# State-space scans of a two-layer fusion model on one Trainium2 core: the sum over states handed from TensorE to accumulating transfers, and projections moved beside the scans

## The chip, the cores and the metric

The kernel runs on one core of a Trainium2 chip. A core has TensorE (PE, matrix products, with a weight load PEld), VectorE (DVE), ScalarE (ACT), GpSimd (POOL), SyncE (SP, which only starts transfers) and 16 DMA engines that all transfers share. The time is the device time of one execution in microseconds (us); lower is better. Three runs of the kernel before gave 1226.75, 1230.86 and 1232.93 us; the median is 1230.86.

## What is computed

Four batches of 512 tokens plus 77 text tokens (589 rows, 256 wide) go through: attention with 16 heads of 16 (image tokens alone), a selective state-space layer, a mixture of 14 experts (one per token), causal attention, and a mixture of 128 experts (two per token). The change touches the first two. Cut to them, the reference is:

```python
qkv = einsum('bysd,ed->byse', x, w_qkv) + b_qkv      # 16 heads of 16
attn = softmax(einsum('bhqd,bhkd->bhqk', q, k) / 4)
h = concat([einsum('bhqk,bhkd->bhqd', attn, v) @ w_out + b_out, txt])
u = layernorm(h)
delta = softplus(einsum('blr,dr->bld', dlow, dt_proj_w) + dt_proj_b)
def step(hs, (dt, b_t, c_t, u_t)):                   # over 589 tokens
    hs = exp(dt[..., None] * A) * hs + (dt * u_t)[..., None] * b_t[:, None, :]
    return hs, sum(hs * c_t[:, None, :], axis=-1)    # 16 states
h = h + y + u * D_skip
```

## The kernel before

Channels lie on the 128 partitions (256 channels are two chunks), tokens along the row. A scan stage of a batch has 16 steps, one for each state n. In a step VectorE does three operations over 128x1180: `drive` (L1552, dBu = dt·u times B_n, which a transfer has spread over the partitions, L453), `recurrence` (L1561, the scan over tokens with the decay dA that ScalarE computed in L1163 and L1164) and `output_gate` (L1569, hC = state times C_n). The sum over the 16 states is TensorE's: `add_state` (L720) multiplies each hC by the identity and accumulates in PSUM banks 5 to 7 ("tail"), on top of u·D_skip from `skip` (L656). After the last state ScalarE copies the sum out (`take_y`, L1185), TensorE turns it back to token rows (`turn_y`, L756) and VectorE adds it to the residual Hs (`add_y`, L1594), and then takes the statistics that the next layer wants (L1600, L1679 to L1684). hC and the states have two buffers each, so `output_gate` n waits until `add_state` n-2 is done.

The attention of the next batch runs beside the scan of a batch. It has two halves. `front(mb, nb)`: for each of 4 head groups of batch mb, project Q and K (L592; ScalarE takes them, L1118), score 4 query tiles (L614), take row maxima on VectorE (L1510, two instructions of 1024 columns for each of the 16 units) and subtract them; beside that TensorE and ScalarE prepare the scan of batch nb (normalise L1134, turn L633, project L640 and L647, softplus L1148 to L1155, `skip` L656). `back(eb, cb)`: 16 units of transposed scores (L698), exponentials on ScalarE (L1172) and weighted values (L711) of batch eb, one unit in each scan step of batch cb; behind the last step come the head turn (L728), values (L1578, L1581), their turn (L737), the output projection (L746), the residual (L1588) and the layer-norm moments (L1521 to L1529). The order is front(0, none), back(0, none), front(1, 0), back(1, 0), front(2, 1), back(2, 1), front(3, 2), back_ahead(3, 2), back(none, 3). `back_ahead` packs 8/5 attention units into each scan step of batch 2, so that the preparation of batch 3's scan also fits in it; `back(none, 3)` has routing work beside the last scan.

All order is written out by hand: five instruction streams with semaphores. POOL has nothing to issue before `late_in`, at about 620 us. SP issues in its own order: the spread loads (four slots; a slot is loaded again when `output_gate` is done with it), and after the scans the first four experts' weights (L494), the biases b2r (L496), and, once all scattered rows have landed (L498), the first token tiles (L505).

## Time and profile before

| | value |
|---|---|
| median of three runs | 1230.86 us |
| profiled execution, own time | 1231.21 us |
| its span | 1229.0 us |
| PE, DVE, ACT, POOL busy in the span | 984.0, 765.6, 444.3, 164.7 us |
| attention and scans (0 to 711 us) | front(0) to 73, back(0) to 129, front(1,0) to 193, back(1,0) to 289, front(2,1) to 350, back(2,1) to 447, front(3,2) to 513, back_ahead to 617, back(none,3) to 711 |
| after the scans | routing to 765, 14 experts to 880, causal attention to 1060, 128 experts to 1229 |

The span is one execution; 2.2 us of the execution's time lie outside it. Busy shares of the whole hide the stages: what ends last has to be read stage by stage. In a view of instructions the number in brackets is the idle time of the engine just ahead of an instruction and who ended it. TensorE's records are doubled for 32-bit operands (a product of two operands shows as two records), so "x8" of L614 is one unit of four products.

### The profile page before, as it was taken

The numbers are of one execution on the slowest core, as the hardware profiler recorded it, in microseconds if no ns is written. First come the engines' busy times: TensorE is split into PE (matmuls) and PEld (weight loads), VectorE is DVE, ScalarE is ACT, GpSimd is POOL, SyncE is SP. The second block draws the span as 40 slices with busy tenths as digits, with TensorE's granted clock in tenths as the row PEclk, the third lists the DMA queues.
The fourth block names the chain that finished last, engine by engine and source line by source line (L and its number), as shares of the span: only waits on it lengthen the run. The fifth ranks groups of instructions, "written<-read, shape, count | busy, mean of one in ns | idle before, by whom it ended". The sixth has DMA issues, their size and how long they took to land.

```text
span 1229.0 us, 14686 instructions
## 1 busy us (share of the span) xinstructions
PE 984.0 (80%) x4854; PEld 532.9 (43%) x4855; DVE 765.6 (62%) x1348; ACT 444.3 (36%) x819; POOL 164.7 (13%) x200
## 2 busy tenths in 40 slices
PE   7989897888988889899757554999578988629990
PEld 2333432234333243333435233999546655514440
DVE  4620579995799956897889971111256777842325
ACT  1046225753247622376364211443222332202220
POOL 1000000000000000000000042333200031256660
PEclk9789899998989988999878865999889999859995
DMA  3079521320213202022147515666430410229967
GB/s 100 1 218 279 189 82 57 119 80 1 82 40 118 97 1 82 1 99 99 53 133 236 185 54 197 211 198 193 162 152 1 187 43 5 78 58 332 397 228 252
DMA packets 75068, 156.59 MB, mean 127 GB/s; under 512 B 11306, under 2 KB 55549, under 8 KB 72832
## 3 DMA queue, kind: packets, MB, share of 16 engines
q1 hardware_dynamic: 67520, 148.11, 36.1%
q0 software_dynamic: 7488, 7.70, 1.9%
q8 instruction: 35, 0.57, 0.2%
q14 instruction: 25, 0.20, 0.1%
HBM read 124.88 MB, written 43.69 MB: 137 GB/s over the span
## 4 chain that ended last, share of the span: by engine, by line
PE 43%; DVE 29%; issue 15%; DMA 5%; POOL 4%; ACT 3%; POOLq 0%; SPq 0%; DVEq 0%; ACTq 0%
DVE hst L1561 10%; PE ps L614 8%; PE ps L592 5%; DVE hC L1569 5%; PE ps L698 4%; PE ps L1092 4%; PE ps L720 3%; PE ps L968 3%; DVE mxn L1510 3%; PE ps L711 2%; PE ps L1040 2%; POOL ys_dram L1468 2%; DMA xg<-xs_dram 2%; PE ps L1080 1%; PE ps L602 1%
## 5 line engine op out<-in xcount | busy, mean ns | idle before, releaser
L1510 DVE TENSOR_REDUCE mxn<-ps 128x2 f32<-128x1024 f32 x128 | 151.4, 1222 | 74.0 <-PE ps L614 73.6
L720 PE MATMUL ps<-hC,ident 128*128 128x512 f32 (+1 forms) x384 | 159.2, 556 | 43.7 <-DVE hC L1569 43.7
L1561 DVE TENSOR_TENSOR_SCAN hst<-dA,dBu 128x1180 f32<-128x1180 f32 x64 | 167.1, 2611 | 0.5
L1172 ACT ACTIVATE Ph<-ps 128x1024 f32<-128x1024 f32 x128 | 124.1, 1022 | 87.2 <-PE ps L698 87.2
L720 PEld LDWEIGHTS ps<-hC,ident 128*128 128x128 f32 x384 | 74.2, 207 | 149.4 <-issue 76.1
L614 PE MATMUL ps<-Kh,Qh 32*128 32x512 f32 x512 | 111.7, 697 | 17.7 <-DVE mxn L1510 15.4
L698 PE MATMUL ps<-Qh,Kh 32*128 32x512 f32 x512 | 96.6, 684 | 7.5 <-ACT Ph L1172 7.3
L1569 DVE TENSOR_TENSOR hC<-hst,bc 128x1180 f32<-128x1180 f32 x64 | 87.2, 1367 | 7.1 <-PE ps L720 7.1
L1552 DVE TENSOR_TENSOR dBu<-dtu,bc 128x1180 f32<-128x1180 f32 x64 | 88.1, 1381 | 1.5 <-DMA bc<-bc_dram 1.5
L1452 POOL COPY xa<-home 128x20 f32<-128x20 f32 x1 | 1.2, 1175 | 619.1 <-DMA home<-in_home 619.1
L1824 DVE TENSOR_TENSOR yo<-ps,b2r 128x256 f32<-128x256 f32 x32 | 13.6, 425 | 107.1 <-PE ps L891 107.1
L592 PE MATMUL ps<-xT,wqk 128*128 128x512 f32 x128 | 72.3, 699 | 6.5 <-DMA wqk<-in_wqk 5.6
L1092 PE MATMUL ps<-ring,xgT 128*64 128x256 f32 x512 | 70.9, 399 | 0.1
L711 PE MATMUL ps<-Ph,Vh 128*32 128x512 f32 x512 | 70.4, 623 | 0.2 <-ACT Ph L1172 0.2
L2081 DVE COPY yo<-ps 128x256 f32<-128x256 f32 x64 | 27.2, 425 | 66.3 <-PE ps L1092 66.3
L1499 POOL DMA_INDIRECT ys_dram<-yo,dest x64 | 62.2, 972 | 40.2 <-issue 23.3
L1163 ACT ACTIVATE dA<-delta,acol 128x590 f32<-128x590 f32 x64 | 50.4, 788 | 46.4 <-DVE hst L1561 45.9
L881 PEld LDWEIGHTS ps<-xgT,W 128*128 128x128 f32 x512 | 64.4, 198 | 3.4 <-ACT xgT L1291 1.8
L881 PE MATMUL ps<-xgT,W 128*128 128x128 f32 x512 | 65.0, 282 | 1.0 <-ACT xgT L1291 1.0
L614 PEld LDWEIGHTS ps<-Kh,Qh 32*128 32x128 f32 x512 | 33.1, 197 | 74.7 <-DVE mxn L1510 48.9
L1479 POOL DMA_INDIRECT xs_dram<-xa,to x40 | 39.5, 988 | 165.3 <-DVE to L1923 152.4
L891 PE MATMUL ps<-W,hidT 128*128 x256 | 60.4, 379 | 0.0
(256 smaller groups left out, 1357.9 us busy)
## 6 DMA issues: line engine op xcount, KB each, us to landing
bc<-bc_dram SPq DMA_DIRECT2D x64, 590.0 KB, 3.8
ring<-in_we SPq DMA_DIRECT2D x16, 2048.0 KB, 13.5
W<-in_w SPq DMA_DIRECT2D x46, 512.0 KB, 4.1
xs_dram<-zeros SPq DMA_DIRECT2D x1, 8224.0 KB, 46.5
xg<-xs_dram SPq DMA_DIRECT2D x16, 514.0 KB, 10.7
yg<-ys_dram SPq DMA_DIRECT2D x12, 640.0 KB, 7.9
ys_dram<-zeros SPq DMA_DIRECT2D x1, 5120.0 KB, 50.8
xs_dram<-zeros SPq DMA_DIRECT2D x1, 4112.0 KB, 19.0
```

The costliest lines, as they stand in the source:

```text
L592: m = nc.tensor.matmul(ps[:, bank, :], wqk[:, hg, which, c, :], xT[:, c, :], start=(c == 0), stop=(c == KC - 1))
L614: m = nc.tensor.matmul(ps[:, hh, :], Qh[HR * hh:HR * (hh + 1), hg, P * i:P * (i + 1)], Kh[HR * hh:HR * (hh + 1), hg, :], start=True, stop= ...
L698: m = nc.tensor.matmul(ps[:, hh, :], Kh[HR * hh:HR * (hh + 1), hg, P * j:P * (j + 1)], Qh[HR * hh:HR * (hh + 1), hg, :], start=True, stop= ...
L711: m = nc.tensor.matmul(ps[HR * hh:HR * (hh + 1), 4, :], Vh[:, j, 4 * hg + hh, :], Ph[:, n % 2, hh, :], start=(j == 0), stop=(j == QT - 1))
L720: m = nc.tensor.matmul(tail[:, lo:hi], ident[:, :], state[:, lo:hi], start=False, stop=(n == NS - 1), skip_group_check=True)
L881: m = nc.tensor.matmul(ps[:, 2 + u, P * f:P * (f + 1)], W1[:, v, c, P * f:P * (f + 1)], xgT[:, u, c, :], start=(c == 0), stop=(c == KC - 1))
L1092: t = nc.tensor.matmul(ps[CAP * k:CAP * (k + 1), 2 + j % 4, 0:D], xgT5[:, j % 2, c, CAP * k:CAP * (k + 1)], weights_of(g % PLACES)[:, 2 * ...
L1172: nc.scalar.activation(Ph[:, n % 2, 2 * g:2 * g + 2, :], ps[:, 2 * g:2 * g + 2, :], ACT.Exp, scale=float(HD) ** -0.5).then_inc(act_p, 1)
L1510: nc.vector.tensor_reduce(slots32(mxn[:, hg % 2, i, :])[:, 2 * g:2 * g + 2, HD], ps[:, 2 * g:2 * g + 2, :], AX.X, ALU.max, negate=True).th ...
L1552: nc.vector.tensor_tensor(dBu[:, k % 3, :, :], dtu[:, :, :], bc[:, k % SLOTS, 0:1, :].to_broadcast([P, KC, LP]), ALU.mult).then_inc(dve_dB ...
L1561: nc.vector.tensor_tensor_scan(hst[:, k % 2, :, :].rearrange("p c t -> p (c t)"), dA[:, k % 2, :, :].rearrange("p c t -> p (c t)"), dBu[:, ...
L1569: nc.vector.tensor_tensor(hC[:, k % 2, :, :], hst[:, k % 2, :, :], bc[:, k % SLOTS, 1:2, :].to_broadcast([P, KC, LP]), ALU.mult).then_inc( ...
```

## The change

For batches 0 to 2 the sum over states no longer passes through TensorE. `skip` closes its PSUM sum at once; `take_y` copies u·D_skip into yS at the start of the scan stage; each hC is then added by a transfer that POOL issues: even states are accumulated onto yS, odd states onto a new buffer yodd (state 1 is a plain copy). `output_gate` n now waits until transfer n-2 has landed. `turn_both` turns and adds both halves by 20 products with the identity, in `front` of the next batch (behind its second unit); `add_y` and the statistics follow there. Batch 3 keeps `add_state` on TensorE.

The Q and K projections of head groups 0 to 2 of the next batch (6 of 8) move from `front` into `back`, behind attention units 3, 4, 7, 8, 11 and 12; they use banks 5 and 6, which the scan no longer holds. `back_ahead` packs 16/9 units into a step; what prepares batch 3's scan comes one to two steps sooner and its transposes no longer stand between `add_state` calls. In the last scan stage `add_y` of batch 2 moves from step 0 to step 2 and the routing scales from 2 to 4. SP loads b2r right behind the last W2 weights, before the experts' first weights, and only two of the four first experts' weights before the row wait; the other two follow behind the first token tiles.

```diff
+    AHEAD = HG - 1
         def units_ahead(n):
-            return range(min(NU, 8 * n // 5), min(NU, 8 * (n + 1) // 5))
+            return range(min(NU, 16 * n // 9), min(NU, 16 * (n + 1) // 9))
...
+            q.dma_start(b2r[:, :, :].rearrange("p e d -> p (e d)"),
+                        A["b2"].rearrange("(o e) d -> o (e d)", o=1).to_broadcast([P, NE1 * D])).then_inc(b2_in, 16)
             q.wait_ge(dve_te0, 1)
             q.wait_ge(dve_slots, 2)
...
+            first_weights(0)
+            first_weights(1)
             q.wait_ge(rows_out, 16 * G)
...
+            def turn_both(b):
+                pe.wait_ge(y_even, 8 * NS * (b + 1))
+                pe.wait_ge(y_odd, 8 * NS * (b + 1))
+                if b + 2 < NB:
+                    pe.wait_ge(act_q, 2 * (HG * (b + 2) + AHEAD))
+                for i in range(NT):
+                    rows = P if i < QT else LP - S
+                    for c in range(KC):
+                        at = D * i + P * c
+                        nc.tensor.matmul(tail[0:rows, at:at + P], yS[:, c, P * i:P * i + rows], ident[:, :], start=True, stop=False)
+                        m = nc.tensor.matmul(tail[0:rows, at:at + P], yodd[:, c, P * i:P * i + rows], ident[:, :], start=False, stop=True)
+                m.then_inc(pe_yt, 1)
             def back(eb, cb):
                 for n in range(NS):
                     if eb is not None:
                         tscores(eb, n)
                         if n:
                             weighted(eb, n - 1)
+                        if n >= QT - 1 and (n - QT + 1) // QT < AHEAD and (n + 1) % QT < 2:
+                            project(eb + 1, (n - QT + 1) // QT, (n + 1) % QT, 5 + (n + 1) % QT)
...
-                    if cb is not None and n >= 2:
-                        add_state(cb, n - 2)
+                        if n >= 2:
+                            add_state(cb, n - 2)
...
+            def add_state(b, n):                       # on POOL
+                k = NS * b + n
+                y, landed = ((yS, y_even), (yodd, y_odd))[n % 2]
+                if n == 0:
+                    pool.wait_ge(act_ys, b + 1)
+                if b or n >= 2:
+                    pool.wait_ge(landed, 8 * NS * b + 16 * (n // 2))
+                if n == 1 and b:
+                    pool.wait_ge(pe_yt, b)
+                pool.wait_ge(dve_hC, k + 1)
+                if n == 1:
+                    nc.gpsimd.dma_start(y[:, :, :], hC[:, k % 2, :, :]).then_inc(landed, 16)
+                else:
+                    nc.gpsimd.dma_start(y[:, :, :], hC[:, k % 2, :, :], accum_op=ALU.add).then_inc(landed, 16)
...
             def output_gate(b, n):
                 k = NS * b + n
                 dve.wait_ge(dve_scan, k + 1)
-                if k >= 2:
-                    dve.wait_ge(pe_y, k - 1)
+                if 2 <= k < NS * (NB - 1) + 2:
+                    dve.wait_ge((y_even, y_odd)[n % 2], 16 * (k // 2))
+                elif k >= 2:
+                    dve.wait_ge(pe_y, n - 1)
...
+                        if u == 1 and nb:
+                            add_y(nb - 1)
+                            route_variances(nb - 1)
+                        if u == 3 and nb:
+                            route_scales(nb - 1)
...
                         recurrence(cb, n)
-                        if n == 0 and eb is None:
-                            add_y(cb - 1)
-                            route_variances(cb - 1)
-                        if n == 2 and eb is None:
+                        if n == 4 and eb is None:
                             route_scales(cb - 1)
                         if n:
                             output_gate(cb, n - 1)
+                        if n == 2 and eb is None:
+                            add_y(cb - 1)
+                            route_variances(cb - 1)
```

What stood on TensorE in two steps of the scan of batch 0, before (L698 and L711 are the attention unit, L720 the state sum):

```order
L698 MATMUL ps<-Qh,Kh 128x512 x4
L711 MATMUL ps<-Ph,Vh 32x512 x4
L720 MATMUL ps<-hC,ident 128x512 x2
L720 MATMUL ps<-hC,ident 128x156
L698 MATMUL ps<-Qh,Kh 128x512 x4
L711 MATMUL ps<-Ph,Vh 32x512 x4
L720 MATMUL ps<-hC,ident 128x512 x2
L720 MATMUL ps<-hC,ident 128x156
```

The same place after (L719 and L732 are the attention unit, L604 a projection of the next batch; lines have moved by the insertions):

```order
L719 MATMUL ps<-Qh,Kh 128x512 x4
L732 MATMUL ps<-Ph,Vh 32x512 x4
L604 MATMUL ps<-xT,wqk 128x512 x2
L719 MATMUL ps<-Qh,Kh 128x512 x4
L732 MATMUL ps<-Ph,Vh 32x512 x4
L604 MATMUL ps<-xT,wqk 128x512 x2
L719 MATMUL ps<-Qh,Kh 128x512 x4
L732 MATMUL ps<-Ph,Vh 32x512 x4
```

The state sums are gone from every step; six of sixteen steps have a projection.

TensorE behind the last step of the scan of batch 0, before, up to the first scores of batch 2 (L728 head turn, L737 value turn, L746 output projection, L756 turn of y, L592 projections):

```order
L728 MATMUL ps<-ident,OT 128x128 x12
L720 MATMUL ps<-hC,ident 128x512 x2
L720 MATMUL ps<-hC,ident 128x156
L728 MATMUL ps<-ident,OT 128x128 x4
L737 MATMUL ps<-ident,vals 128x128 x4
L720 MATMUL ps<-hC,ident 128x512 x2
L720 MATMUL ps<-hC,ident 128x156
L737 MATMUL ps<-ident,vals 128x128 x4
L746 MATMUL ps<-wo,valsT 128x256 x8
L756 MATMUL ps<-ident,yS 128x128 x8
L756 MATMUL ps<-ident,yS 78x128 x2
L592 MATMUL ps<-xT,wqk 128x512 x4
```

The same place after (L749, L758, L767 are head turn, value turn and output projection, L626 the scores, L789 and L790 the pair of products of `turn_both`, ten pairs in all):

```order
L749 MATMUL ps<-ident,OT 128x128 x16
L758 MATMUL ps<-ident,vals 128x128 x8
L767 MATMUL ps<-wo,valsT 128x256 x8
L626 MATMUL ps<-Kh,Qh 128x512 x8
L789 MATMUL ps<-ident,yS 128x128
L790 MATMUL ps<-ident,yodd 128x128
```

No state sum, no turn of y and no projection stands between the scan and the scores any more; y's turn comes behind the second unit of scores.

## Rows read from the trace of the kernel before

**Rows 1.** Stretches: us, busy (count) of PE, PEld, DVE, ACT, POOL, PEclk, DMA share, GB/s
```profile
73.89:128.34 54.45, 51.48 (x297) 17.26 (x296) 3.18 (x7) 33.96 (x38) 0.00 (x0) 0.95 1.10 295
276.16:293.02 16.86, 14.07 (x65) 8.70 (x63) 9.33 (x33) 3.92 (x7) 0.00 (x0) 1.00 0.00 1
293.02:351.22 58.20, 51.82 (x214) 22.18 (x214) 42.13 (x40) 16.52 (x25) 0.00 (x0) 0.94 0.16 52
514.12:611.07 96.95, 86.00 (x401) 34.78 (x402) 88.17 (x69) 57.61 (x75) 0.00 (x0) 0.92 0.22 75
```
**Rows 2.** Timeline of one step of the scan of batch 0 (start, duration)
```profile
231.22 2.61 DVE L1561 TENSOR_TENSOR_SCAN hst<-dA,dBu 128x1180 f32<-128x1180 f32 x1
...
232.24 1.14 PE L698 MATMUL ps<-Qh,Kh 32*128 32x512 f32 x8
...
233.31 1.07 PE L711 MATMUL ps<-Ph,Vh 128*32 128x512 f32 x8
...
233.75 1.36 DVE L1569 TENSOR_TENSOR hC<-hst,bc 128x1180 f32<-128x1180 f32 x1
235.03 1.38 DVE L1552 TENSOR_TENSOR dBu<-dtu,bc 128x1180 f32<-128x1180 f32 x1
...
235.16 2.25 PE L720 MATMUL ps<-hC,ident 128*128 128x512 f32 x6 [0.78 <-DVE hC L1569]
```
**Rows 3.** Stretches, one scan step, then 35 us of the last stage
```profile
210.81:215.92 5.11, 5.10 (x25) 1.91 (x24) 5.11 (x5) 4.16 (x6) 0.00 (x0) 1.00 0.36 119
...
1115.00:1150.00 35.00, 35.00 (x258) 17.31 (x252) 11.05 (x31) 9.68 (x26) 24.43 (x26) 1.00 1.02 397
```
**Rows 4.** Landing of L453 (spread load), then issue and landing of L1459 (POOL scatter)
```profile
DMA to landing us min/median/max: 3.3/3.8/9.1
...
L1459 POOL DMA_INDIRECT xs_dram<-xa,slots x20: 967/972/1140, 719.0 to 744.3; - x20
...
DMA to landing us min/median/max: 2.4/3.0/7.5
```
**Rows 5.** Timeline behind the scan of batch 0
```profile
273.50 2.66 DVE L1569 TENSOR_TENSOR hC<-hst,bc 128x1180 f32<-128x1180 f32 x2
...
279.71 2.15 PE L720 MATMUL ps<-hC,ident 128*128 128x512 f32 x6
...
282.13 3.62 PE L746 MATMUL ps<-wo,valsT 128*128 128x256 f32 x16
...
286.68 3.62 PE L592 MATMUL ps<-xT,wqk 128*128 128x512 f32 x8
...
288.85 1.21 DVE L1594 TENSOR_TENSOR Hs<-Hs,ps 128x1024 f32<-128x1024 f32 x1
...
293.02 2.36 DVE L1510 TENSOR_REDUCE mxn<-ps 128x2 f32<-128x1024 f32 x2
```
**Rows 6.** VectorE's maxima: group in 293.02:351.22 (busy, mean ns, idle), then two units
```profile
L1510 DVE TENSOR_REDUCE mxn<-ps 128x2 f32<-128x1024 f32 x32 | 37.8, 1221 | 15.3 <-PE ps L614 15.2
...
134.80 2.36 DVE L1510 TENSOR_REDUCE mxn<-ps 128x2 f32<-128x1024 f32 x2 [3.31 <-PE ps L614]
...
306.74 2.36 DVE L1510 TENSOR_REDUCE mxn<-ps 128x2 f32<-128x1024 f32 x2 [0.63 <-PE ps L614]
```
**Rows 7.** Waits of VectorE in 514:611: total us, times, longest
```profile
DVE hC L1569 <- PE ps L720: 7.1, 4, 2.2
```
**Rows 8.** Timeline between the scans of batches 2 and 3
```profile
619.58 1.39 DVE L1538 SCALAR_TENSOR_TENSOR delta<-xb,sp 128x1180 f32<-128x1180 f32 x1 [8.50 <-ACT sp L1155]
...
629.13 3.90 PE L656 MATMUL ps<-uT,dskd 128*128 128x512 f32 x8 [6.09 <-DVE Hs L1596]
```
**Rows 9.** Timeline of SP and POOL ahead of the first expert tile
```profile
743.88 0.64 SPq L496 DMA_DIRECT2D b2r<-in_b  x1
744.27 0.97 POOL L1459 DMA_INDIRECT xs_dram<-xa,slots  x1 [0.30 <-issue]
751.80 4.03 SPq L505 DMA_DIRECT2D xg<-xs_dram  x5
```

More of the change, by code:

```diff
@@ L513, in _ @@
                 tile_load(v, v, True)
+                if v % 2:
+                    for w in range(v + 1, min(v + 3, XB)):
+                        first_weights(w)
             with q.Fori(1, MT // XB) as i:
@@ L579, in project @@
                     pe.wait_ge(x_in, 16 * (b + 1))
-                    if b:
-                        pe.wait_ge(dve_h1, 2 * b)
-                    else:
+                    if b == 0:
                         pe.wait_ge(wq_in, 16)
+                    if b >= 2:
+                        pe.wait_ge(act_ys, b - 1)
                 if b == 0 and hg == 1 and which == 0:
                     pe.wait_ge(wq_rest_in, 16)
+                if b and hg and bank > 4:
+                    pe.wait_ge(act_q, 2 * (HG * b + hg - 1) + which + 1)
                 if bank == 4:
@@ L627, in turn_tokens @@
                 pe.wait_ge(act_xn, b + 1)
-                if b and b < NB - 1:
+                if b == 0:
+                    pe.wait_ge(act_q, 2 * (HG + AHEAD))
+                elif b < NB - 1:
                     pe.wait_ge(dve_h2, b)
@@ L681, in front @@
                         if i in (1, 2):
-                            if hg + 1 < HG:
+                            if hg + 1 < HG and (mb == 0 or hg + 1 >= AHEAD):
                                 project(mb, hg + 1, i - 1, 4)
-                            else:
+                            elif hg + 1 == HG:
                                 project_v(mb, i - 1)
@@ L787, in back @@
                     project_out(eb, 1)
-                if cb is not None:
+                if cb == NB - 1:
+                    add_state(cb, NS - 2)
+                    add_state(cb, NS - 1)
                     turn_y(cb)
             def back_ahead(eb, cb):
-                for n in range(NS):
-                    for u in units_ahead(n):
-                        tscores(eb, u)
-                        if u:
-                            weighted(eb, u - 1)
-                    if n == 10:
-                        weighted(eb, NU - 1)
-                        turn_heads(eb, range(HG))
-                    if n == 12:
-                        for half in range(2):
-                            project_out(eb, half)
-                    if n == 14:
-                        turn_tokens(eb, low)
-                    if n >= 2:
-                        add_state(cb, n - 2)
-                    if n == 11:
-                        for half in range(2):
-                            turn_values(eb, half)
+                for u in range(NU):
+                    tscores(eb, u)
+                    if u:
+                        weighted(eb, u - 1)
+                weighted(eb, NU - 1)
+                turn_heads(eb, range(HG))
+                for half in range(2):
+                    turn_values(eb, half)
+                for half in range(2):
+                    project_out(eb, half)
+                turn_tokens(eb, low)
                 project_x(eb, low)
-                add_state(cb, NS - 2)
                 project_dt(eb, low)
-                add_state(cb, NS - 1)
-                turn_y(cb)
+                turn_both(cb)
                 skip(eb)
@@ L1215, in back @@
             def back(eb, cb):
+                if cb is not None and cb < NB - 1:
+                    take_y(cb)
                 for n in range(NS):
@@ L1233, in back @@
                     take_vals(eb, 1)
-                if cb is not None:
+                if cb == NB - 1:
                     take_y(cb)
             def back_ahead(eb, cb):
+                take_y(cb)
                 for n in range(NS):
@@ L1449, in _ @@
             nc.gpsimd.memset(Vh[:, :, :, HD:HD + 1].rearrange("p j h o -> p (j h) o"), 1.0).then_inc(pool_init, 1)
+            def add_state(b, n):
[10 more added lines that the diff above has]
+                    nc.gpsimd.dma_start(y[:, :, :], hC[:, k % 2, :, :]).then_inc(landed, 16)
+                else:
+                    nc.gpsimd.dma_start(y[:, :, :], hC[:, k % 2, :, :], accum_op=ALU.add).then_inc(landed, 16)
+            for b in range(NB - 1):
+                for n in range(NS):
+                    add_state(b, n)
             pool.wait_ge(late_in, 16 * N_LATE)
```

118 lines of the change are left out of this document (55 added, 63 removed).

## Prediction

> **What bounds the kernel now.** I read the stretches by stage first, then the timeline of one scan step, then the tail between two stages, then who VectorE waits for. In a scan step VectorE never stops: the three instructions of 2.61, 1.36 and 1.38 us follow each other with small overlaps [rows 2], and in the 5.11 us from the start of one scan to the next it is busy for 5.11 [rows 3]. So the step is 5.1 us because of VectorE, and TensorE's state sum (2.25 us, [rows 2]) lies under it. Taking it away gains nothing inside the steps of batches 0 and 1. The time is elsewhere, in five places:
> - the tail behind the last step: 16.86 us in which VectorE works 9.33 [rows 1];
> - `front`: 58.20 us, VectorE busy 42.13 [rows 1], 15.2 of the rest ahead of its maxima, waiting for scores [rows 6];
> - back_ahead: 96.95 us, of which VectorE waits 7.1 for the state sum [rows 1, 7];
> - 8.50 us before batch 3's step sizes, waiting for the softplus [rows 8];
> - the wait for the scattered rows ahead of the experts [rows 9].
>
> **The change, part by part**, against the profiled execution (1231.2 us; the median is 1230.9, the same to 0.4 us).
>
> *Projections of batch 1, moved into back(0, none).* Nothing else runs there: TensorE is busy 51.48 of 54.45 us [rows 1]. Two projections take 3.62 us [rows 5], so one takes 1.81 and six 10.9. At most the 3 us of idle time hide some of it: a cost of 7.9 to 10.9; I take 10. In front(1, 0) two of them stood ahead of the first scores, where VectorE waited 3.31 us [rows 6]; that goes whole: 3.3. Four stood between units. What one costs VectorE there is 0.63 us where it stands alone (a unit of maxima, 2.36 us, covers most of it, [rows 6]) and 1.81 at most: 2.5 to 7.2 for four. The 15.2 us of waits stand against 12 blocks that TensorE has between units (6 projections, 2 of V, and four of the scan's preparation), 1.27 us each; four of them: 5.1. Sum for batch 1: +3.3 + 5.1 - 10 = -1.6, a small loss.
>
> *Batches 2 and 3: tail and front.* Their projections lie under a scan step: an attention unit is 1.14 + 1.07 us [rows 2], with a projection 4.0, under 5.10. In the tail, the last state sum (2.15 us, [rows 5]) and the one before it no longer stand between the head turn and the output projection; I put that at 3.3 us: the 2.15 and 1.2 for the head turn that waited behind a sum. Moments then end at 288.85 - 3.3 = 285.55 (before, they ended as `add_y` began, [rows 5]). Scores need only the residual, so the first maxima start there and not at 293.02: 7.4 us gained. Of this, `add_y` and the statistics (288.85 to 293.02, 4.2 us) are only moved: VectorE does them behind its second unit. Ahead of them it waits for `turn_both`: 20 products of 128 columns; eight of 256 columns take 3.62 us [rows 5], so 0.23 each and 4.6 us in all, of which VectorE's own unit of 2.36 covers about half: 2.5 (bounds 0 and 4.6). With the 5.1 from the projections inside front: 7.4 + 5.1 - 4.2 - 2.5 = 5.8 for each batch, 11.6 for both.
>
> *back_ahead.* The 7.1 us of waits for the state sum go. What is late next is the attention unit itself: 16 units with nothing beside them, tail included, took 54.45 us [rows 1], so up to 3.4 us a unit; at 16/9 units a step that is up to 6.0, above 5.10, for nine steps: 0 to 8.1 us of new waits for the decay behind the exponentials on ScalarE. I leave 3 of them: +4 (bounds -1 and 7).
>
> *Preparation of batch 3.* Normalising and the turns come a step or two sooner and no state sums stand between them, and a step is 5.10 us: the wait of 8.50 [rows 8] goes: +8.5 (at least 5).
>
> *Start of the last scan.* `add_y` of batch 2 is now in step 2. Behind it on TensorE's queue wait `skip` (3.90 us at the low clock, [rows 8]), the first routing turns and the first state sum; ScalarE waits for a routing turn with the decay of step 3 queued behind it. VectorE has some 6 us of work over that (statistics, drive, part of a scan) against 8 to 10 us of chain: -3.5 (0 to -7).
>
> *SP's loads ahead of the experts.* b2r and four weight loads fall between POOL's last scatter, issued by 745.2, and the landing that SP saw at 751.80, 6.6 us later, against a median landing of 3.0 [rows 4, 9]. b2r is now earlier and two weight loads later: +3.3 (0 to 3.6).
>
> Sum: -1.6 + 11.6 + 4 + 8.5 - 3.5 + 3.3 = 22.3; 1231.2 - 22.3 = **1209 us**. All of it supposes that the accumulating transfers cost nothing.
>
> *The transfers.* No row shows one. What they must keep: transfer n starts when hC n is done, and hC n+2 starts two steps less one hC later, 10.2 - 1.36 = 8.84 us [rows 2, 3]. Up to there the wait is hidden. And per step the 16 DMA engines must do one spread load and one accumulation in 5.10 us. The spread load of 604 KB takes 0.36 x 5.11 = 1.8 us of all engines [rows 3]; the fastest stretch moved 397 GB/s at a share of 1.02, 1.5 us for the same bytes [rows 3]. An accumulation moves at least one such leg, 1.5 us, and at most three (read, read, write, none overlapped) at the slower rate, 5.4. With the spread load 3.3 to 7.2 a step. I take two legs, 3.0 to 3.6, since a copy's read and write overlap in the spread load already: 4.8 to 5.4, at the limit. Landing: POOL's issue takes 0.97 us [rows 4]; a spread load lands in 3.8, so 2.0 besides its 1.8; then 1.0 + 2.0 + 3.3 = 6.3, and 8.1 where the next spread load shares the engines with it. Bounds 4.5 to 10.2. I take 8.1, hidden by 0.7 us. Queued behind a late transfer is all: hC n+2, the next drive and scan, the slot that SP may load again.
>
> The Trainium skill (Collectives: The Full Stack, "The bandwidth ceiling") says that the adding unit costs nothing itself and that a reducing transfer has half a copy's rate because both sources pass one read ring; no row here shows it. By that rule the two-leg value would hold and the sum stay 1209.
>
> Another rule speaks against the change. First the row: POOL's scatters beside a busy VectorE take 967 to 1140 ns, none more [rows 4]. The Trainium skill (SBUF — State Buffer, "SBUF: two separate sides") warns that GpSimd cannot write its descriptors while VectorE runs an instruction in a two-port mode; its section "Who interferes with whom" excepts tensor_tensor and tensor_reduce. By the warning a transfer would start up to a VectorE instruction later (2.61 us, [rows 2]), land after 10.7, and the kernel would be slower as in the first rival; by the exception, and by the row, nothing changes.
>
> **Rivals.**
> 1. *The transfers set the pace of 48 steps* (slower side). Place: `output_gate` of batches 0 to 2. It decides from a landing of 8.84 us or from 5.10 us of engine time in a step. At a landing of 10.2 a pair of steps is 1.4 us longer: 24 x 1.4 = 33, giving 1242. At three legs a step is 7.2: 48 x 2.1 = 101, giving 1310. For it: nothing of the kind was measured, and my own value is near the limit. Against it: the share of 0.36 beside a whole share of 1.
> 2. *TensorE falls to its lower level.* In scan steps it was at 1.00 with almost no pause [rows 3]; now it has 2.2 us of work in most steps. In front it stands at 0.94 of the higher level [rows 1]; if each front starts at the lower one (1.2 GHz, as the `skip` of 3.90 us shows it, [rows 8]), `turn_both` takes 9.2 us, 4.6 more three times with batch 2's and some products beside it, about 10 us: 1219. In the scan itself a unit of 4.4 us still fits.
> 3. *The projections were free where they stood.* If each of the 12 inside front costs only 0.63 us, three fronts gain 2.5 instead of 5.1 each: 8 us less, 1217.
> 4. *The sum stays off the path but the early work isn't early*: softplus or ScalarE's exponentials hold back_ahead up: 8 of the 12.5 us lost, 1217.
>
> **How the numbers follow.** Forecast (transfers hidden, terms about as sized) 0.50, with its own range 1199 to 1218; rival 1 0.25; rival 2 0.12; rival 3 0.06; rival 4 0.07. A difference under 0.5% (6 us: 1225 to 1237) can't be told from none. Faster: the forecast, 0.50, and most of rivals 2 to 4, 0.16: 0.66. Same: the rest of these and the mild end of rival 1 (a landing of 9 to 9.6): 0.12. Slower: 0.22. Range 1196 to 1256: below it lies little: all terms at their good ends together would give 42 us and 1189, and no two of them hang together; above it the three-leg case and landings past 10.8, some 0.15.
>
> **What would show it.** The step of the scans of batches 0 and 1: still 5.10 us, with no wait of L1569's successor for a transfer, shows the transfers hidden; a step of 5.4 to 7.2 with that wait is rival 1. Landings of the accumulations near 8 us, DMA share near 0.9 in the scans. The first stage back(0, none) longer by 10, front(1, 0) shorter by 8; from the last hC of batches 0 and 1 to the next maxima 9.5 us and not 16.86, the front behind it about as long as before. No wait of 8.5 before the step sizes of batch 3; a new one of some 3 us for dA in step 3 or 4 of the last scan. The first token tiles asked for 3 us sooner behind the last scatter. PEclk under 0.8 in scans and at a front's start is rival 2. The forecast is wrong if the scan stages grow, or if the tail shrinks but the front grows by as much.

## The result and the profile after

The changed kernel takes **1253.7 us** (median of 10 runs, 1247.7 to 1256.1); the kernel before 1230.4 in the same comparison. Ratio 1.018, 95% interval 1.015 to 1.020 (over twelve runs of it; the two medians alone are 23.3 us apart, 1.9%): slower by 1.8%, where 1209 was forecast. Its profiled execution took 1244.7 us (span 1242.9), 9 under the median, so its stages flatter it.

One part of the change is not in my description of it, and the prediction has no term for it. In `front`, the products that prepare the next scan stand later on TensorE's queue: the turn of the tokens two units of scores later, the projection of x one, `project_dt` (the projection that the step sizes come from) one.

```diff
-if (hg, i) == (0, 1):    turn_tokens(nb)
+if (hg, i) == (0, 3):    turn_tokens(nb)
-if (hg, i) == (1, 0):    project_x(nb)
+if (hg, i) == (1, 1):    project_x(nb)
-if (hg, i) == (1, 3):    project_dt(nb)
+if (hg, i) == (2, 0):    project_dt(nb)
```

The stages of the changed kernel, then one scan stage of the kernel before (columns as in [rows 1]): the scan of batch 0; front(2, 1) from its first maxima, and two pieces of it; the scan of batch 1; back_ahead.

```profile
197.60:283.60 86.00, 67.48 (x292) 18.88 (x288) 82.30 (x50) 56.54 (x72) 12.82 (x15) 0.80 0.79 186
295.10:311.80 16.70, 10.99 (x58) 7.67 (x58) 10.20 (x22) 3.39 (x9) 0.00 (x0) 0.76 0.00 1
325.00:333.00 8.00, 6.39 (x26) 1.74 (x24) 5.94 (x5) 0.66 (x1) 0.00 (x0) 0.88 0.58 168
333.00:345.00 12.00, 12.00 (x30) 5.18 (x32) 4.18 (x4) 5.71 (x7) 0.00 (x0) 0.51 0.23 96
367.50:456.50 89.00, 69.11 (x296) 19.67 (x288) 82.45 (x50) 56.85 (x72) 12.55 (x15) 0.77 0.76 180
535.50:633.30 97.80, 63.99 (x321) 24.45 (x314) 87.54 (x70) 62.26 (x81) 12.54 (x15) 0.78 0.75 181
```
```profile
194.20:276.20 82.00, 69.49 (x352) 24.82 (x347) 81.83 (x49) 53.19 (x66) 0.00 (x0) 0.98 0.26 89
```
Read the fourth column against the first. Before, VectorE was busy 81.83 of 82.00 us of a scan; now 82.30 of 86.00 and 82.45 of 89.00. The scans grew, by 4 and 7 us. The DMA share went from 0.26 to 0.79, and TensorE's granted clock from 0.98 to 0.80.

What VectorE waited for up to the end of back_ahead (190 to 640 us; total, times, longest), then the landing of the accumulating transfers and of the spread loads:

```profile
DVE mxn L1548 <- PE ps L626: 36.1, 24, 5.6
DVE Hs L1628 <- PE ps L767: 11.1, 4, 5.1
DVE Hs L1634 <- PE ps L790: 10.3, 2, 5.4
DVE dBu L1590 <- DMA bc<-bc_dram: 10.3, 15, 1.4
DVE hC L1609 <- DMA yodd<-hC: 9.7, 3, 6.6
...
DMA to landing us min/median/max: 4.8/6.9/10.3
...
DMA to landing us min/median/max: 3.7/5.3/10.9
```
Two waits of the kernel before in the same stretch:

```profile
DVE mxn L1510 <- PE ps L614: 36.7, 26, 6.2
...
DVE dBu L1552 <- DMA bc<-bc_dram: 0.2, 1, 0.2
```
The transfers land in 6.9 us at the median, and VectorE waits for one three times only, each time ahead of the last state of a batch. It waits 15 times for a *spread load*, which now lands in 5.3 us and not in 3.8 [rows 4]; before, that wait was 0.2 us. A third wait is new: 10.3 us for `turn_both` (L790). The wait for scores, from which the moved projections were to take their share, is as long as it was: 36.1 us against 36.7.

The waits for step sizes and for the state sum are gone [rows 7, 8]. The table of stages goes by VectorE's marks in the two profiles; "scan" is from the first scan instruction to the end of the last hC.

| stage | before | after | difference |
|---|---|---|---|
| scan of batch 0 | 79.4 | 83.5 | +4.1 |
| its tail, to the first maxima | 16.9 | 11.5 | -5.4 |
| front(2, 1), to the first scan instruction | 61.4 | 75.0 | +13.6 |
| scan of batch 1 | 79.7 | 86.5 | +6.8 |
| its tail | 16.9 | 10.4 | -6.5 |
| front(3, 2) | 66.4 | 71.2 | +4.8 |
| back_ahead, to the step sizes | 102.3 | 95.1 | -7.2 |
| last scan | 87.9 | 93.3 | +5.4 |
| slots of batch 3 to the first expert output | 27.2 | 21.7 | -5.5 |

Up to the step sizes of batch 0 one profile says little: five profiles of kernels that are alike up to there (the kernel before and four below built on it) have them at 172.8 to 181.2 us, mean 176.9; six with the change's code at 181.5 to 187.1, mean 185.2. So batch 1's part costs 8.3 us, and this profile of the changed kernel, with 181.5, is the quickest of the six. The rows add up to 10.2 us, and with 3.4 more up to the scan of batch 0 to 13.5 of the 13.9 between the two spans; the medians are further apart because this profile is a quick one. In five other kernels that make all the transfers whole (below), the scans of batches 0 and 1 took 84.6 to 87.9 and 85.5 to 88.0 us. The single fronts vary as well. In *e_spwait* and *e_light*, which have the same order, they took 71.2 and 74.7, and 75.3 and 71.3. The two together are steady: 146.2, 145.9 and 146.6 us, against 127.8 before and 127.2 to 130.6 in the four kernels built on it.

Three places show how time is lost. First, the last state of a batch (VectorE at the end of the scan of batch 0; start, duration):

```profile
279.31 1.36 DVE L1609 TENSOR_TENSOR hC<-hst,bc 128x1180 f32<-128x1180 f32 x1
282.23 1.39 DVE L1609 TENSOR_TENSOR hC<-hst,bc 128x1180 f32<-128x1180 f32 x1 [1.56 <-DMA yodd<-hC]
```
Between hC of state 14 and hC of state 15 stands no drive and no scan, so the last one could start at 280.67, 4.0 us after hC of state 13 was done (276.64), and not 8.84 us as in the other steps. State 13's transfer was issued at 277.18, lands 5.0 us later and is still late: by 1.56 us here, 1.57 in batch 1.

Second, the end of back_ahead: VectorE, POOL and SP.

```profile
623.95 1.36 DVE L1609 TENSOR_TENSOR hC<-hst,bc 128x1180 f32<-128x1180 f32 x1
631.89 1.39 DVE L1609 TENSOR_TENSOR hC<-hst,bc 128x1180 f32<-128x1180 f32 x1 [6.57 <-DMA yodd<-hC]
633.19 1.38 DVE L1576 SCALAR_TENSOR_TENSOR delta<-xb,sp 128x1180 f32<-128x1180 f32 x1
...
621.83 0.86 POOL L1485 DMA_DIRECT2D yodd<-hC  x1 [4.24 <-DVE hC L1609]
...
622.01 11.66 SPq L458 DMA_DIRECT2D bc<-bc_dram  x4
```
State 13's transfer is issued at 621.83; SP issues spread loads of batch 3 from 622.01 on, because the preparation came early, as meant. Transfer and loads share the DMA engines (share 1.01 to 1.05 in each 4 us from 624 to 636), the transfer lands after 10 us, and hC of state 15 waits 6.57 us. The new step sizes, no longer late themselves, stand right behind it: a wait of 8.50 [rows 8] became one of 6.57, of which some 1.5 stays without the loads (*hybrid_late*, below).

Third, the middle of front(2, 1): TensorE, then VectorE.

```profile
299.52 0.80 PE L789 MATMUL ps<-ident,yS 128*128 128x128 f32 x2
...
305.88 0.38 PE L790 MATMUL ps<-ident,yodd 128*78 128x128 f32 x2
...
311.75 3.21 PE L626 MATMUL ps<-Kh,Qh 32*128 32x512 f32 x8 [4.43 <-DVE mxn L1548]
...
334.12 4.47 PE L661 MATMUL ps<-xpo,dtw 64*128 64x512 f32 x8
338.51 2.09 PE L626 MATMUL ps<-Kh,Qh 32*128 32x512 f32 x8
...
306.30 1.22 DVE L1634 TENSOR_TENSOR Hs<-Hs,ps 128x1024 f32<-128x1024 f32 x1 [5.43 <-PE ps L790]
...
340.64 2.36 DVE L1548 TENSOR_REDUCE mxn<-ps 128x2 f32<-128x1024 f32 x2 [5.63 <-PE ps L626]
```
`turn_both` takes 6.7 us (299.52 to 306.26) and VectorE waits 5.43 of them, then works 4.2 us on y and its statistics while TensorE waits 4.43. Later TensorE pauses again between units that have no projection between them (busy 6.39 us of 8.00 from 325 to 333), and its clock is at 0.51 from 333 to 345: `project_dt` takes 4.47 us, and VectorE waits 5.63. The projections went out, and the front became 13.6 us longer in this profile (18.4 the two together).

### The profile page after: what moved, and what is told of

Read it like the earlier page. It is cut to its first block and busy times, and to the rows that moved or that the text cites. A ratio compares the mean times of both kernels' runs of the same rounds, so it can differ in the third digit from the quotient of the medians.

```text
span 1242.9 us, 14393 instructions
## 1 busy us (share of the span) xinstructions
PE 950.1 (76%) x4656; PEld 513.9 (41%) x4657; DVE 766.7 (62%) x1348; ACT 441.9 (36%) x819; POOL 205.0 (16%) x248
## 3 DMA queue, kind: packets, MB, share of 16 engines
q0 software_dynamic: 14400, 36.71, 13.5%
## 5 line engine op out<-in xcount | busy, mean ns | idle before, releaser
L1548 DVE TENSOR_REDUCE mxn<-ps 128x2 f32<-128x1024 f32 x128 | 151.7, 1222 | 67.6 <-PE ps L626 66.9
L626 PE MATMUL ps<-Kh,Qh 32*128 32x512 f32 x512 | 124.4, 763 | 31.0 <-DVE mxn L1548 28.4
L719 PE MATMUL ps<-Qh,Kh 32*128 32x512 f32 x512 | 116.6, 737 | 32.4 <-ACT Ph L1194 31.8
L1485 POOL DMA_DIRECT2D yS<-hC x24 | 20.8, 866 | 476.8 <-DVE hC L1609 476.8
L1590 DVE TENSOR_TENSOR dBu<-dtu,bc 128x1180 f32<-128x1180 f32 x64 | 88.1, 1382 | 16.0 <-DMA bc<-bc_dram 15.9
L732 PE MATMUL ps<-Ph,Vh 128*32 128x512 f32 x512 | 80.9, 708 | 3.4 <-ACT Ph L1194 3.4
L719 PEld LDWEIGHTS ps<-Qh,Kh 32*128 32x128 f32 x512 | 36.0, 207 | 109.3 <-ACT Ph L1194 96.4
L604 PE MATMUL ps<-xT,wqk 128*128 128x512 f32 x128 | 75.3, 719 | 5.4 <-DMA wqk<-in_wqk 5.4
L1865 DVE TENSOR_TENSOR yo<-ps,b2r 128x256 f32<-128x256 f32 x32 | 13.6, 425 | 106.4 <-PE ps L913 106.4
L626 PEld LDWEIGHTS ps<-Kh,Qh 32*128 32x128 f32 x512 | 35.5, 213 | 89.2 <-DVE mxn L1548 70.2
L2122 DVE COPY yo<-ps 128x256 f32<-128x256 f32 x64 | 27.2, 425 | 66.9 <-PE ps L1114 66.9
L741 PE MATMUL ps<-hC,ident 128*128 128x512 f32 (+1 forms) x96 | 46.0, 629 | 20.5 <-DVE hC L1609 20.3
```

Source lines behind the costliest of these rows:

```text
L604: m = nc.tensor.matmul(ps[:, bank, :], wqk[:, hg, which, c, :], xT[:, c, :], start=(c == 0), stop=(c == KC - 1))
L626: m = nc.tensor.matmul(ps[:, hh, :], Qh[HR * hh:HR * (hh + 1), hg, P * i:P * (i + 1)], Kh[HR * hh:HR * (hh + 1), hg, :], start=True, stop= ...
L719: m = nc.tensor.matmul(ps[:, hh, :], Kh[HR * hh:HR * (hh + 1), hg, P * j:P * (j + 1)], Qh[HR * hh:HR * (hh + 1), hg, :], start=True, stop= ...
L732: m = nc.tensor.matmul(ps[HR * hh:HR * (hh + 1), 4, :], Vh[:, j, 4 * hg + hh, :], Ph[:, n % 2, hh, :], start=(j == 0), stop=(j == QT - 1))
L1548: nc.vector.tensor_reduce(slots32(mxn[:, hg % 2, i, :])[:, 2 * g:2 * g + 2, HD], ps[:, 2 * g:2 * g + 2, :], AX.X, ALU.max, negate=True).th ...
L1590: nc.vector.tensor_tensor(dBu[:, k % 3, :, :], dtu[:, :, :], bc[:, k % SLOTS, 0:1, :].to_broadcast([P, KC, LP]), ALU.mult).then_inc(dve_dB ...
```

## Experiments

Each ratio is to runs of the kernel before on the same chip; differences in us without another name are between medians, against the changed kernel's 1253.7. First, four kernels for traffic, clock and projections.

*e_light*: transfers almost without traffic (most of the sum over the states is left out).

```diff
-dma_start(y[:, :, :], hC[:, k % 2, :, :], accum_op=ALU.add)
+dma_start(y[:, :, 0:4], hC[:, k % 2, :, 0:4], accum_op=ALU.add)
```


> The changed kernel with each accumulating transfer of 4 columns of a state instead of 590 (so most of the state sum of batches 0 to 2 is left out), every wait kept. Theory: the traffic of the transfers delays the spread loads and each other; in the profile 15.9 us of waits of the dBu products for bc (11 of them in the scans of batches 0 to 2) and 9.7 us of hC for yodd. They go, and the median falls from 1253.7 by 17 to 21 us, to 1233 to 1237; the scans of batches 0 and 1 go back to 82 us, the fronts stay at 72 and 68 us with TensorE's clock at 0.8 in the scans. The 4.04 us wait for bc in the last scan stays, since SP waits there for the first state sum. Rival (the clock alone): within 4 us of 1254.

Measured: 1235.3 us, ratio 1.004 (1.002 to 1.007): **18.4 us less**, as expected. The scans of batches 0 and 1, then two of VectorE's waits (190 to 640 us):

```profile
201.40:283.40 82.00, 66.59 (x296) 19.25 (x288) 81.87 (x50) 56.82 (x72) 17.17 (x15) 0.81 0.35 97
367.80:449.70 81.90, 68.81 (x296) 19.62 (x288) 81.77 (x50) 56.59 (x72) 16.87 (x15) 0.76 0.35 97
...
DVE Hs L1634 <- PE ps L790: 10.5, 2, 5.6
...
DVE hC L1609 <- DMA yodd<-hC: 1.4, 1, 1.4
```
The waits for bc are gone up to 640 us, the scans are at 79.3 and 79.3, back_ahead to the step sizes at 88.6. POOL issues as many transfers as in the changed kernel, each even slower (1.20 us at the median against 0.86), and TensorE's clock is as low (0.81, 0.76); so it is the bytes, not the issuing and not the clock, that made the scans longer. The fronts stay at 75.3 and 71.3. The last scan took 96.3 us, 3.0 more than in the changed kernel; its longest wait for a decay dA is 3.4 us there against 0.9. And the kernel with almost free transfers is still no faster than the kernel before: the traffic alone does not explain the miss.

*e_fill*: TensorE's clock in the scans brought back by useless work.

```diff
+def filler(b, n):                  # where add_state(b, n) stood before
+    pe.wait_ge(dve_hC, NS * b + n + 1)
+    for w in (4, 4, 1):
+        matmul(ps[:, 7, 0:P * w], ident, ident repeated w times, start=True, stop=True)
```


> The changed kernel with its transfers as they are, and in the scans of batches 0 to 2 three products on TensorE (512, 512 and 128 columns, constant operands, result thrown away in a bank that nobody reads) at each of the places where the state sum stood before, with the same wait for hC. Theory: about half of the loss is TensorE's clock, which stood at 0.80, 0.77 and 0.78 in the scans and at 0.79, 0.73 and 0.51 in the fronts behind them. Then the useless products bring it back near 0.95, the front behind scan 0 goes from 72.4 to 64 us or less, the one behind scan 1 from 68.6 to 64, back_ahead's attention units stay under a step, and the median falls from 1253.7 by 12 to 16 us, to 1238 to 1242. Rival (transfers alone cost the time; the clock is off the path): the scans keep their waits for bc and yodd, the fronts their length, and the time stays within 3 us of 1254 or rises by the tails.

Measured: 1268.2 us, ratio 1.030 (1.025 to 1.034), **14.5 us more**. The scans of batches 0 and 1, then back_ahead:

```profile
201.60:288.70 87.10, 82.25 (x386) 30.20 (x378) 82.37 (x49) 56.71 (x72) 12.82 (x15) 0.94 0.78 184
375.30:465.50 90.20, 81.87 (x382) 30.87 (x378) 82.37 (x50) 56.75 (x72) 12.55 (x15) 0.96 0.77 178
543.80:646.50 102.70, 88.38 (x397) 35.71 (x394) 87.62 (x69) 57.72 (x75) 12.55 (x15) 0.88 0.65 156
```
The clock did come back, 0.80 to 0.94 and 0.77 to 0.96, and nothing got shorter by more than 1.0 us: the scans took 84.6 and 87.7, the fronts 78.2 and 70.2, and back_ahead to its step sizes 108.5 us instead of 95.1. My theory that the clock in the scans was half of the loss fell. The clock in the fronts is not tested by this run: it did not come back in front(2, 1) (0.50 to 0.54 in three stretches of 9 us). The run shows something else. In back_ahead the useless products stand in the old order of steps, and TensorE has no room for them (a wait of 8.4 us for the step sizes is back).

*e_fill_light*: both edits.

> Both edits at once: useless products in the former places of the state sum, and transfers of 4 columns (most of the state sum of batches 0 to 2 left out). If clock and traffic are two separate causes, the gains add up: 1253.7 - 14 - 19 = about 1221, 10 us under the kernel before. If one causes the other (late scans letting TensorE idle), the sum of the two single gains is clearly more than what this kernel gains.

Measured: 1259.4 us, ratio 1.024 (1.020 to 1.028). Scans 79.3 and 79.3, fronts 73.8 and 75.3, back_ahead 108.9. With the traffic gone, the useless work costs 24.1 us (1259.4 against 1235.3), 20.3 of it in back_ahead (108.9 against 88.6). Beside the useless work the bytes cost 8.8 us and not 18.4 (1268.2 against 1259.4): 13.6 us come back in the two scans, and none in back_ahead (108.5 and 108.9), where TensorE was late anyway. So traffic and clock are not two parts of the loss, and taking the sum off TensorE is worth much in back_ahead alone.

*e_ahead0*: `AHEAD = 0`, all projections in front again (in ScalarE's order too).

> The changed kernel with the projections of every batch back inside front, transfers and everything else as in it. By the prediction's terms the moved projections cost 1.6 us for batch 1 and gain 5.1 us in each of the fronts of batches 2 and 3, and 3.6 us in the tail: 1253.7 + 16 = about 1270. Rival: back(0, none) pays 7 us for them and the fronts, bound by the low clock and the chain of the step sizes, give nothing back: 1247 to 1250.

Measured: 1249.4 us, ratio 1.015 (1.010 to 1.020): 4.2 us less, with an interval that overlaps the changed kernel's. So the moved projections brought nothing, and perhaps cost some us; a gain as forecast (this kernel at 1270) is excluded. Step sizes of batch 0 come at 179.3 and not at 185.2 (mean of six). Tail and front of batches 2 and 3 take 84.4 and 88.9 us, 173.3 together, against 86.4 and 81.6, 168.0 together (167.4 in *e_spwait*, 168.9 in *e_light*). In one profile each, then, moving the projections gained 5.3 us over these two batches and lost 5.9 in batch 1.

Then four kernels for the fronts, the last scan and SP's loads.

*e_early*: preparation at its earlier places (all three products for batch 0, `project_dt` alone for the others).

```diff
-if (hg, i) == (0, 3):                  turn_tokens(nb)
+if (hg, i) == ((0, 3) if nb else (0, 1)):
-if (hg, i) == (1, 1):                  project_x(nb)
+if (hg, i) == ((1, 1) if nb else (1, 0)):
-if (hg, i) == (2, 0):                  project_dt(nb)
+if (hg, i) == (1, 3):
```


> The changed kernel with the scan's preparation back at its earlier places in front: the turn of the tokens two units sooner for batch 0, the projection of x one unit sooner for batch 0, project_dt one unit sooner for all. Theory: the later places are part of why the fronts did not get shorter; the 5.6 us that VectorE waits in each front stand behind project_dt, and one unit sooner that block no longer meets the projection of group 3 at the low clock: -2 to -3 us in each of three fronts, 1245 to 1248. Rival: the block only moves to another unit, the wait goes with it: within 3 us of 1254.

Measured: 1243.4 us, ratio 1.011 (1.007 to 1.015): **10.3 us less**, more than either theory. The same stretch of front(2, 1) (TensorE, with its granted clock in the last row):

```profile
337.19 2.26 PE L626 MATMUL ps<-Kh,Qh 32*128 32x512 f32 x8 [1.31 <-DVE mxn L1548]
339.38 2.34 PE L661 MATMUL ps<-xpo,dtw 64*128 64x512 f32 x8
341.65 1.14 PE L626 MATMUL ps<-Kh,Qh 32*128 32x512 f32 x8
...
330.00:345.00 15.00, 12.61 (x56) 4.88 (x56) 11.16 (x11) 3.87 (x6) 0.00 (x0) 1.00 0.41 150
```
`project_dt` takes 2.34 us, no wait of VectorE for scores is longer than 2.1 us in these two fronts, and the fronts take 68.0 and 66.9 us instead of 75.0 and 71.2. The gain is in batches 1 and 2's preparation; batch 0's step sizes came no earlier (187.4). The same product took 4.47 us in both fronts of the changed kernel and of all five others that have neither this edit nor *e_ahead0*'s, and 2.34 in both fronts of the kernel before and the four built on it. *e_ahead0*, with the late place but with projections between the units, had 2.34 in front(2, 1) (clock 1.00) and 4.47 in front(3, 2) (clock 0.50). So the late place does not always bring the fall, and the bare units are not needed for it.

*e_noturn*: y of batches 0 and 1 left out (so it is missing in the result).

```diff
-for i in range(NT):            # products of turn_both
+for i in range(1):
-add_y(nb - 1)
+memset that signals; the statistics of Hs without y
```


> The changed kernel without the late addition of y for batches 0 and 1: of turn_both two of 10 products per buffer's 5 tiles remain there, and add_y is a memset that signals; so y of these two batches is left out of the result. Statistics stay. In the profile of the changed kernel VectorE waits 5.4 and 4.9 us for turn_both, adds for 1.6 us, and TensorE then idles 4.4 us and works at 0.57 and 0.50 of its clock in parts of the same front. Theory (the late y costs the front twice, directly and through the clock that falls behind the gap): 5.5 + 1.6 us directly and some 4 more from the clock in each of two fronts, 1253.7 - 20 = 1234. Rival (only the direct cost counts): -12, 1241 to 1242. Second rival (the front is bound by the chain of the step sizes, so the time comes back as a wait there): less than -5.

Measured: 1242.0 us, ratio 1.009 (1.005 to 1.012): 11.6 us less, the direct cost, as the rival said. The fronts took 67.8 and 67.7; the clock is still at 0.50 from 331 to 340 us there, so that fall does not come from the products of `turn_both` that are gone. The fronts are 10.7 us shorter by this edit and 11.3 by *e_early*'s, and they had become 18.4 longer. The two would account for all of it if they add up, which no run tests.

*e_spwait*: SP's wait for the first state sum of batch 3 (`pe_y`), with b1c and W2 behind it, at `n == SLOTS + 3` instead of `SLOTS`. The rows of the changed kernel that led to it (SP, then VectorE):

```profile
646.40 0.33 SPq L458 DMA_DIRECT2D bc<-bc_dram  x1
659.64 0.33 SPq L490 DMA_DIRECT2D b1c<-in_b1c  x1
...
665.73 1.39 DVE L1590 TENSOR_TENSOR dBu<-dtu,bc 128x1180 f32<-128x1180 f32 x1 [4.04 <-DMA bc<-bc_dram]
```


> The changed kernel with SP's wait for the first state sum of batch 3 (and b1c and the W2 loads behind it) three spread loads later. In the profile of the changed kernel SP stood in that wait until 659.6, and VectorE waited 4.04 us at 665.7 for the spread load that was queued behind it, then 1.59 us for another beside the W2 loads. Theory: -4 to -5 us, 1249. Rival (the state is late anyway by the chain add_y, skip, routing turn, dA): the wait goes to dA: -1 or less.

Measured: 1251.2 us, ratio 1.013 (1.009 to 1.018). The 4.04 us wait is gone (the longest for bc is 2.0) and the last scan takes 91.1 instead of 93.3. The difference of 2.5 us in the medians is not larger than these four runs' own scatter (1240 to 1252).

*b_sploads*: the kernel before with SP's load order alone.

> The kernel before with one edit: b2r loaded right behind the last W2 load, two of the four first weight loads behind the first two token tiles (and the memory placed as in the changed kernel, so that this is possible). The prediction gave this 3.3 us (0 to 3.6). Between the two profiles, from the slots of the last batch to the first expert output 27.2 us became 21.7: 5.5. Theory: 1230.4 - 5 = 1225. Rival: the loads were waited for by nobody else, and the gain of 5.5 came from the routing that moved: under 1.5 us.

Measured: 1227.7 us, ratio 0.997 (0.995 to 0.999). From the slots to the first expert output 21.0 us (740.91 to 761.91) instead of 27.2. The part does what it should, though the medians show 2.6 us of the 6.2.

The last three put together what had paid: transfers in back_ahead alone, and SP's loads.

*hybrid*: the kernel before, with back_ahead, `turn_both` for batch 2, the start of the last scan, and SP's loads as in the changed kernel; `add_state` by transfer for b == 2 alone.

> The kernel before with only three parts of the change: transfers for batch 2 alone (in back_ahead, with its attention units and preparation sooner, turn_both ahead of skip and add_y in step 2 of the last scan), and SP's loads ahead of the experts. Batches 0 and 1 are as before: state sums on TensorE, projections in front, y added at the end of the stage. Theory: back_ahead and the wait ahead of the step sizes were 102.3 us before (517.3 to 619.6) and 95.1 in the changed kernel, SP's loads gave 2.7 us alone, the last scan costs 5.4: 1230.4 - 7.2 - 2.7 + 5.4 = 1226, faster than both. Rival (the traffic beside VectorE's steps is worth more than the sum on TensorE here too): 1231 or more.

Measured: **1220.4 us**, ratio 0.993 (0.990 to 0.996), faster than both and than the 1226 expected. Back_ahead to the step sizes 92.9 us (102.3 before), last scan 93.6 (87.9), slots to output 21.2 (27.2): -9.4 + 5.7 - 6.0 = -9.7 in the profiles, against 8.7 between the medians (1229.1 for the kernel before beside it). Of the 9.7, SP's loads are 6.0, and back_ahead net of the longer last scan 3.7. By the medians SP's loads alone give 2.6 (*b_sploads*), which leaves 6.1 for the rest; its interval (0.995 to 0.999) touches this one's and lies apart from *hybrid_both*'s. So the transfers are not the whole gain. And since back_ahead's denser packing and earlier preparation came with them, no run shows what the transfers alone give. With state sums on TensorE in batches 0 and 1, their fronts are 61.4 and 66.3, as before.

*hybrid_late*: SP waits for `y_odd` at 112 (state 13 landed) ahead of batch 3's first spread load.

> The same with SP's first spread loads of batch 3 behind the landing of state 13 of batch 2. In the changed kernel hC of state 15 waited 6.57 us for that landing, which took 10 us because three spread loads were issued right behind it; e_light, without the traffic, waited 1.4 us there. Theory: the transfer lands in about 7 us, hC waits 3 us less, and the loads still land before the first product that needs them: -3 to -4 us against the kernel beside it, 1222 to 1223. Rival: the spread loads are then late for the first step (5.3 us of landing): no gain or a loss of 2.

Measured: 1223.0 us, ratio 0.993 (0.991 to 0.996). Both halves are in the profile: the wait for yodd fell from 6.1 to 1.5 us and back_ahead from 92.9 to 88.8, but the first two products of the last scan wait 2.90 and 0.80 us for bc, and from the step sizes to the first scan instruction it takes 9.2 us instead of 5.4. The collision's 4 us are real; the remedy pays them back, and the kernel is no faster than *hybrid* (the rival's outcome).

*hybrid_both*: *hybrid_late* with `e_spwait`'s edit too.

> The same as the kernel beside it and SP's wait for the first state sum of batch 3 three spread loads later, which gave 2.5 us (1253.7 to 1251.2) in the changed kernel: 1220. Rival: with the last transfers ahead of it the last scan's chain is bound elsewhere, nothing gained.

Measured: 1218.9 us, ratio 0.990 (0.987 to 0.993). VectorE's waits, first of hybrid, then of this kernel (500 to 625 us):

```profile
DVE hC L1607 <- DMA yodd<-hC: 6.1, 1, 6.1
```
```profile
DVE dBu L1588 <- DMA bc<-bc_dram: 4.0, 2, 3.4
...
DVE hC L1609 <- DMA yodd<-hC: 1.5, 1, 1.5
```
The intervals of the three hybrids overlap; that they beat the kernel before by 0.7 to 1.0% is shown (some 0.3 of it is SP's loads), which of them is best is not.

## Why the prediction was wrong, by its own steps

**Right: the step itself.** VectorE bounds a scan step, and taking the sum off TensorE gained nothing inside a step of batches 0 and 1 (scans of 79.3 and 79.3 us in e_light, 79.4 and 79.7 before).

**Right: the transfers' own size.** Landing 6.9 us (I took 8.1, bounds 4.5 to 10.2). Engine time: (0.79 x 86.0 - 0.26 x 82.0) / 16 = 2.9 us each, against my 3.0 to 3.6. POOL's issue took 858 ns at the median and 1097 at most, so no transfer's issue waited out a VectorE instruction of 2.61 us. The Trainium skill (Collectives: The Full Stack, "The bandwidth ceiling") gives a reducing transfer half a copy's rate; 2.9 us is 1.9 times the 1.5 of the fastest stretch [rows 3] and 1.6 times the spread load's own 1.8, which is near it, but no run here measures the engine time of a plain copy of this kind.

**Wrong: "the transfers cost nothing".** This is the step that failed first. I tested one consumer, `output_gate`, against one limit, 8.84 us. For the last state of each batch the limit is 4.0 us, which my own landing of 8.1 exceeds by 4 us, and there the wait came each time (1.56, 1.57 and 6.57 us); the other 45 had none. And I did not ask what the transfers do to the *other* transfer in the step. The spread load went from 3.8 to 5.3 us, which `drive` waits for; and I had computed a load of 4.8 to 5.4 us of engines in a step of 5.10 and called it hidden. Without the bytes the kernel is 18.4 us faster. Rival 1 had the right sign and too large a size (33, giving 1242), at another place: not `output_gate` in every step, but bc, and the last state of each batch. But this step is not the whole miss. With the transfers almost free the kernel took 1235.3 us (e_light), still 26 over the forecast of 1209, and these lie in the terms for tail and front of batches 2 and 3 (+7.3 us in its profile against the kernel before, -11.6 forecast) and for batch 1 (+8.3 against +1.6).

**Wrong: the front.** I wrote +5.1 for projections that leave, -4.2 for `add_y` moved, -2.5 for `turn_both`, and with the tail +5.8 a batch. Tail and front together lost 8.2 us in batch 2 and gained 1.7 in batch 3, where I had 5.8 gained in each. The tail's 7.4 came out as 5.4 and 6.5. `turn_both` cost 5.4 and 4.9 and not 2.5: its products took 6.7 us and not 4.6, a good half of them at the low level (0.43 us each, the later ones 0.22). Late y as a whole costs 11.6 us (e_noturn), against 2 x 6.7 by my terms, so that was about right in sum. What had no term at all was the order: `project_dt` one unit later costs 10.3 us over the fronts (e_early). And +5.1 a front for projections was a division of waits by blocks: the waits for scores stayed at 36 us, and e_ahead0 has 5.3 us for tails and fronts of both batches, where I had 10.2 in the fronts alone.

**Wrong: batch 1.** Forecast -1.6; the step sizes of batch 0 come 8.3 us later on the mean of the profiles. The cost of the six projections was sized well: the values of batch 0 are taken at 117.5 to 122.1 us, mean 119.8, in the five profiles without them and at 125.8 to 132.0, mean 129.3, in the six with them, 9.5 us later (I took 10). But of the 8.4 that front(1, 0) was to give back, 1.2 came.

**Right: back_ahead and the step sizes.** I gave +4 and +8.5 = 12.5. Without traffic it is 102.3 - 88.6 = 13.7; with it 7.2, since the last transfers collide with batch 3's spread loads.

**Right in sign: the start of the last scan.** -3.5 forecast, -5.4 found over the whole last scan. I followed the chain on TensorE and ScalarE; the larger part, a wait of 4.04 us, went over SP's queue, where a spread load stood behind the wait for the first state sum; with that wait gone the last scan is 2.2 us shorter (e_spwait).

**Too low: SP's loads.** +3.3 forecast, 5.5 in the trace (b_sploads: 6.2 in the trace, 2.6 in the median).

**Rival 2 (TensorE's clock)**: the fall in the scans was foreseen and is there (0.98 to 0.80), but raised again it brought nothing (e_fill). What cost time was a fall in the middle of front, 0.51 from 333 to 345 us, which I had not placed. **Rival 3** (0.63 us for each projection inside front, 2.5 a front) fits the 5.3 us that e_ahead0 shows for two batches, though that includes their tails, and in front(1, 0) only 1.2 of 8.4 us came. **Rival 4** did not occur: the step sizes followed at once.

What stays open: the parts do not add up exactly (costs of 18.4 + 11.6 + 10.3 + 4.2 + 2.5 = 47.0, against gains of 5.4 + 6.5 in the tails, 13.7 in back_ahead without traffic and 5.5 from SP's loads, leave 15.9, and 23.3 was measured), and costs taken from medians stand there beside gains taken from single profiles; why front(1, 0) gave so little back; and what brings the clock down in the middle of front.

## What to carry to other kernels

When work is taken from an engine and given to the DMA queues, check not only whether its own consumer can wait for it, but what every transfer already in that stretch lands at with the new load beside it, and who waits for those. Take a deadline at the ends of a pipeline too: the last step has less work behind it than the others. Take the work off an engine only in the stage where that engine sets the pace: here one stage of four (back_ahead) held the gain, and a kernel with the change there, and SP's loads, beat both. Before changing the order of small pieces in a stage with pauses, give the order a term of its own: read each piece's duration at both levels of the clock, and ask who waits for it.

## What the hardware did that I had not expected

- Accumulating transfers of 604 KB within the on-chip memory landed in 4.8/6.9/10.3 us (min/median/max) at a DMA share under 0.8 over the stretch, and made broadcast loads from another queue land 1.5 us later at the median. With 4 columns each they landed in 2.5/3.3/5.0.
- Back at a clock of 0.94 in the scan of batch 0, TensorE still began front(2, 1) at 0.62 (e_fill, first 9 us), as in the kernel before and the changed one. Behind the scan of batch 1, at 0.96, it began front(3, 2) at 0.81, where the changed kernel had 0.62 and the kernel before 0.53. So no simple rule comes out of these profiles.
- The same preparation product, with one place or the other on TensorE's queue, took 2.34 or 4.47 us, and one unit of scores was enough to change it in both fronts (e_early); with the late place and projections between the units, one front had the one value and one the other (e_ahead0).
